# Value products of the second wide attention layer: the lower half made in the product-key layer and kept in device memory

## The edit

In the "keys" layer the lower column half of the values (two of the four products of a batch) is no longer computed. All sixteen of these products are computed in the product-key layer, one for each of its tiles, after the transposes of head 5, into bank 6; ScalarE copies the result after the sigmoid of head 7. Four tiles are gathered in the upper half of `W1ALL` and stored to device memory with one DMA (1 MB), and the context of the next four tiles is loaded behind it. The "keys" layer loads a batch's half (256 KB) into `VW`.

```diff
+    def values_sync(sp, ctxT_v):
+        sp.dma_start(ctx_group, ctxT_v[:, 0:GROUP]).then_inc(v_ctx_in, 16)
+        for g in range(GROUPS):
+            sp.wait_ge(v_low, V_LOW + TPG * (g + 1))
+            sp.dma_start(keys_values[g * GROUP:(g + 1) * GROUP, :].rearrange("(t p) n -> p t n", p=P), VS)\
+              .then_inc(v_stored, 16)
+            if g + 1 < GROUPS:
+                sp.dma_start(ctx_group, ctxT_v[:, (g + 1) * GROUP:(g + 2) * GROUP]).then_inc(v_ctx_in, 16)
...
 # TensorE, product-key layer
+        def ahead(last_, i, t):
+            if t == 0:
+                pe.wait_ge(v_ctx_in, V_CTX + 16 + 4 * i)
+            if last_ > 0:
+                pe.wait_ge(act_ready[1], 2 * i + 3)
+            pe.matmul(bank[6][:], ctx_group[:, t * P:(t + 1) * P], WV3[:, 0:GROUP],
+                      start=True, stop=True).then_inc(v_made, 1)
...
                 last.then_inc(wT_done, 1)
+                if h == 5:
+                    ahead(last_, i, t)
                 if h == 0:
                     pe.wait_ge(act_ready[1], 2 * i + 2)
+                    if first > 0:
+                        pe.wait_ge(v_low, V_LOW + i)
...
 # ScalarE, product-key layer, behind the eight heads of a tile
                 if h == 6 and last_ > 0:
                     lowered(first + 1, i + 1, t + 1)
+            act.wait_ge(v_made, V_MADE + i + 1)
+            if t == 0 and first > 0:
+                act.wait_ge(v_stored, V_STORED + 4 * i)
+            act.activation(VS[:, t, :], bank[6][:], ACT.Copy).then_inc(v_low, 1)
...
 # ScalarE, start of the third attention layer
                 act.wait_ge(w_in[layer_of[A.kind]], 16 * 9)
+                act.wait_ge(v_stored, V_STORED + 16 * GROUPS)
...
 # SyncE, "keys" layer
+        def load_values(sp, b, half_):
+            cols = slice(half_ * GROUP, (half_ + 1) * GROUP)
+            sp.dma_start(VW[:, :, cols], keys_values[bass.ds(b * SEQ, SEQ), cols].rearrange("(k p) n -> p k n", p=P))\
+              .then_inc(v_in[half_], 16)
...
+                if A.kind == "keys":
+                    load_values(sp, 0, 0)
                 with sp.Fori(0, BATCH - 1) as b:
                     sp.wait_ge(ctx_ready, A.ctx + b + 1)
                     sp.dma_start(ctxT_in[:], ctxT_v[:, bass.ts(b + 1, SEQ)]).then_inc(ctx_in, 16)
+                    if A.kind == "keys":
+                        sp.wait_ge(w_av, A.pairs + PAIRS * b + 4)
+                        load_values(sp, b + 1, 0)
...
 # TensorE, wide layers: the weighted values
-                if u == 0:
+                if A.kind == "keys":
+                    if u < 2:
+                        pe.wait_ge(v_in[0], V_IN[0] + 16 * (b + 1))
+                    pe.wait_ge(w_v_out, A.values + 2 * b + min(u, 1) + 1)
+                elif u == 0:
                     pe.wait_ge(w_v_out, A.values + 4 * b + 3)
...
 # TensorE and VectorE, wide layers: a step
-                if u < 3:
+                if A.kind == "keys":
+                    if u in (1, 2):
+                        values(b, u + 1, heads_so_far)
+                elif u < 3:
                     values(b, u + 1, heads_so_far)
                 elif more:
                     values(b + 1, 0, heads_so_far)
```

More of the change, by code:

```diff
@@ L203, in build @@
         w_av, w_ot = sem("w_av"), sem("w_ot")
+        v_in, V_IN = [ctx_all_in], (16,)
+        v_ctx_in, V_CTX = nat_in, 16 * BATCH
+        v_stored, V_STORED = x_in, 16
         w_qk, w_qk_out, w_v, w_v_out = sem("w_qk"), sem("w_qk_out"), sem("w_v"), sem("w_v_out")
@@ L263, in build @@
         S["routed_out"] = nc.dram_tensor("routed_out", [SLOTS * P, D], F32).ap()
-        S["W1ALL"] = W1ALL
+        S["W1ALL"], S["WV3"] = W1ALL, WV3
+        keys_values = nc.dram_tensor("keys_values", [TOKENS, GROUP], F32).ap()
+        S["keys_values"] = keys_values
+        S["v_sems"] = v_ctx_in, v_stored
+        S["v_counts"] = V_CTX, V_STORED
         ffn = feed_forward(nc, ctx, sb, sem, S, w)
@@ L303, in _ @@
                     ffn.clear_routed(sp)
+                    ffn.values_sync(sp, ctxT_v)
                     if len(plan) > layer_of["ffn2"]:
@@ L962, in norm @@
                 if not known_below(b, 1):
-                    pe.wait_ge(w_v_out, A.values + 4 * b)
+                    if A.kind == "keys":
+                        pe.wait_ge(w_v_out, A.values + 2 * b)
+                    else:
+                        pe.wait_ge(w_v_out, A.values + 4 * b)
                 for i in range(TPB):
@@ L987, in values @@
                     pe.wait_ge(w_ln_out, A.batches + b + 1)
+                elif A.kind == "keys":
+                    pe.wait_ge(w_ln_out, A.batches + b + 1)
+                    pe.wait_ge(w_v_out, A.values + 2 * b + v - 2)
                 else:
@@ L1039, in weighted @@
                         pe.wait_ge(w_ln_out, A.batches + b + 2)
-                    elif u >= 2:
+                    elif u >= 2 and A.kind == "rows":
                         pe.wait_ge(w_v_out, A.values + 4 * b + 3 + u)
@@ L1086, in wide_tensor @@
             queries_keys(0, 0)
-            values(0, 0, None)
+            if A.kind == "rows":
+                values(0, 0, None)
             queries_keys(0, 1)
@@ L1194, in values @@
                 half_, kt = v // 2, v % 2
-                dve.wait_ge(w_v, A.values + 4 * b + v + 1)
+                dve.wait_ge(w_v, A.values + (4 * b + v if A.kind == "rows" else 2 * b + v - 2) + 1)
                 if not known_below(b, 1):
@@ L1260, in step @@
                     penalty(b + 1)
-                if u < 3:
+                if A.kind == "keys":
+                    if u in (1, 2):
+                        values(b, u + 1)
+                elif u < 3:
                     values(b, u + 1)
@@ L1295, in wide_vector @@
             queries_keys(0, 0)
-            values(0, 0)
+            if A.kind == "rows":
+                values(0, 0)
             wide_parts(dve, step)
@@ L1515, in feed_forward @@
     routed_x, routed_out, W1ALL = S["routed_x"], S["routed_out"], S["W1ALL"]
+    WV3, keys_values = S["WV3"], S["keys_values"]
+    v_ctx_in, v_stored = S["v_sems"]
+    V_CTX, V_STORED = S["v_counts"]
+    VS = W1ALL[:, TOKENS:2 * TOKENS].rearrange("p (t n) -> p t n", t=TPG)
     zrow = sb("zrow", [P, D])
@@ L1524, in feed_forward @@
     more_W1 = sb("more_W1", [P, SLOTS - 16, 256])
+    ctx_group = more_W1[:].rearrange("p a b -> p (a b)")[:, 0:GROUP]
     W1R += [more_W1[:, n, :] for n in range(SLOTS - 16)]
@@ L1588, in feed_forward @@
     sh_down, sh_out, sh_added = sem("sh_down"), sem("sh_out"), sem("sh_added")
+    v_made, v_low, V_MADE, V_LOW = up_done[0], act_ready[0], 4 * GROUPS, 4 * GROUPS
     class Programs:
@@ L1908, in tensor1 @@
         steps1(pe, step)
+        pe.wait_ge(v_low, V_LOW + TILES)
         prepare_tensor(pe)
@@ L2705, in feed_forward @@
     F.prepare_squares, F.ternary, F.abs_sums, F.abs_total = prepare_squares, ternary, abs_sums, abs_total
+    F.values_sync = values_sync
     F.clear_routed, F.routed_sync, F.gather_routed = clear_routed, routed_sync, gather_routed
```

## The program it belongs to

```python
# fourth attention: 16 heads of 64, keys and values from the context, which never changes
v = _split_heads(ctx_1024 @ Wv)                  # Wv: 128 x 1024
attn = softmax(q @ k.T / sqrt(64) + mask)
hidden = (attn @ v).transpose(...).reshape(B, S, 1024) @ Wo
...
# second feed-forward: two sets of 32 keys per head, 8 heads, the 8 best sums of 32 x 32
sim = einsum('pbnhk', q, keys_p)
scores, idx = top_k(sim, 8)
sc, pk = top_k(scores[0][..., :, None] + scores[1][..., None, :], 8)
hmid = sigmoid(sc) * gelu(x @ down[indices])
out = einsum(hmid, up[indices])
```

## The kernel as it stood

| | before |
|---|---|
| time, median of 3 runs | 1469.32 us (1468.84 to 1473.71) |
| the profiled execution's own time | 1468.57 us |
| its span in the profile | 1466.8 us |
| busy: PE / DVE / ACT / POOL | 89% / 67% / 59% / 48% of the span |
| chain that ended last, by engine | PE 66%, DVE 13%, ACT 8%, issue 7%, POOL 4%, DMA 1% |
| DMA, mean | 21 GB/s |

### One profiled run, no edit

The page is one execution under the profiler, slowest core; times in us unless marked ns, Lnnn a source line. Parts: engine busy times, 40 slices in busy tenths (PEclk is TensorE's granted clock), DMA queues, the critical chain, the costliest instruction groups (busy, mean ns, idle before and its releaser), DMA issues.

```text
span 1466.8 us, 30541 instructions
## 1 busy us (share of the span) xinstructions
PE 1304.3 (89%) x9638; PEld 930.1 (63%) x9638; DVE 986.1 (67%) x3505; ACT 872.7 (59%) x1860; POOL 711.0 (48%) x968
## 2 busy tenths in 40 slices
PE   5998899999999778888887888859799999998998
PEld 2554457777777567777774455537577777776665
DVE  6567377667766689988985555523666667665566
ACT  3666556666666577877864666513566666664421
POOL 5442045555454399999983333041654444543300
PEclk9999999999999989999999999979899999999999
DMA  2007000000000200000000000052000000000000
GB/s 74 16 19 273 10 8 5 1 2 4 4 4 4 85 1 1 1 1 0 1 1 1 1 2 1 2 153 82 21 7 4 4 4 4 4 0 1 1 15 15
DMA packets 25758, 30.61 MB, mean 21 GB/s; under 512 B 4144, under 2 KB 21824, under 8 KB 25152
## 3 DMA queue, kind: packets, MB, share of 16 engines
q1 hardware_dynamic: 23056, 25.87, 5.5%
q0 software_dynamic: 1024, 2.10, 0.5%
q10 hardware_dynamic: 1584, 1.44, 0.4%
HBM read 24.29 MB, written 5.11 MB: 20 GB/s over the span
## 4 chain that ended last, share of the span: by engine, by line
PE 66%; DVE 13%; ACT 8%; issue 7%; POOL 4%; DMA 1%; DVEq 0%; ACTq 0%; SPq 0%; POOLq 0%
PE bank L1011 8%; PE bank L1046 8%; PE bank L1024 6%; PE bank L998 4%; PE bank L977 4%; DVE sb_both L2065 4%; PE bank L978 3%; PE bank L990 3%; PE bank L435 3%; PE bank L492 2%; ACT sb_KM L652 2%; ACT bank L1959 2%; PE bank L2582 2%; PE bank L2098 2%; PE bank L2099 2%
## 5 line engine op out<-in xcount | busy, mean ns | idle before, releaser
L1315 POOL TENSOR_TENSOR sb_both<-sb_both,sb_winv 128x512 f32<-128x512 f32 x256 | 261.0, 1041 | 321.6 <-DVE sb_winv L1227 321.6
L1117 ACT ACTIVATE sb_both<-sb_both,sb_wneg 128x256 f32<-128x256 f32 x512 | 253.0, 495 | 128.2 <-DVE sb_wneg L1221 128.2
L1991 POOL TENSOR_TENSOR sb_KM<-sb_OT 128x1024 f32<-128x1024 f32 x128 | 240.1, 1912 | 17.6 <-DVE sb_QT L2031 7.2
L1221 DVE CUSTOM_DVE_ANT_0 sb_both<-bank,sb_pen 128x256 f32<-128x256 f32 x512 | 182.1, 420 | 0.0
L1879 PE MATMUL bank<-sb_ident,sb_both 128*128 128x128 f32 x1024 | 137.8, 286 | 45.9 <-DVE sb_both L2065 23.6
L2065 DVE SCALAR_TENSOR_TENSOR sb_both<-sb_KM,sb_best,bank 128x1024 f32<-128x1024 f32 x128 | 158.6, 1273 | 14.4 <-ACT bank L1959 13.7
L1959 ACT ACTIVATE bank<-sb_KM 128x1024 f32<-128x1024 f32 x128 | 130.1, 1024 | 48.0 <-DVE sb_both L2065 32.7
L1879 PEld LDWEIGHTS bank<-sb_ident,sb_both 128*128 128x128 f32 x1024 | 119.4, 147 | 59.5 <-DVE sb_both L2065 33.0
L1024 PE MATMUL bank<-sb_ident,sb_both 128*128 128x128 f32 x1024 | 134.9, 275 | 16.8 <-DVE sb_QT L1234 14.4
L1024 PEld LDWEIGHTS bank<-sb_ident,sb_both 128*128 128x128 f32 x1024 | 118.8, 142 | 36.0 <-issue 22.3
L1011 PE MATMUL bank<-sb_KM 64*128 64x256 f32 x1024 | 130.1, 394 | 0.0
(11 more groups left out here) (319 smaller groups left out, 2543.8 us busy)
## 6 DMA issues: line engine op xcount, KB each, us to landing
sb_ctxT_in<-in_ctxT SPq DMA_DIRECT2D x24, 128.0 KB
routed_x<-sb_zrow SPq DMA_DIRECT2D x1, 1472.0 KB, 10.0
sb_W1ALL<-routed_x SPq DMA_DIRECT2D x5, 256.0 KB, 4.8
routed_out<-sb_both SPq DMA_DIRECT2D x5, 256.0 KB, 2.3
sb_XO<-in_ctx SPq DMA_DIRECT2D x8, 128.0 KB, 2.0
sb_WKQ<-in_WKQ SPq DMA_DIRECT2D x1, 1024.0 KB, 8.9
sb_F<-in_F SPq DMA_DIRECT2D x1, 1024.0 KB
sb_W1ALL<-in_ctxT SPq DMA_DIRECT2D x1, 1024.0 KB, 6.0
```

The lines of the kernel that those rows point to most:

```text
L1117: last = act.activation(p, p, ACT.Exp, scale=-1.0, bias=wneg[:, t % 4, h, i:i + 1], accum_out=wsum[:, t % 4, h, i:i + 1])
L1221: dve.tensor_tensor_reduce(PRW[:, t % 4, h, i, :], s[:, h, i, :], mask, -1.0, BIG, ALU.add, ALU.min, wneg[:, t % 4, h, i:i + 1]).then_inc( ...
L1315: pool.tensor_tensor(p, p, winv[:, t % 4, :, i:i + 1].broadcast_to([P, 2, SEQ]), ALU.mult).then_inc(w_norm, 1)
L1991: pool.tensor_tensor(dst, s[:, h, 0, :].unsqueeze(2).broadcast_to([P, NK, NK]), s[:, h, 1, :].unsqueeze(1).broadcast_to([P, NK, NK]), ALU. ...
```

## Forecast, written ahead of the run

TensorE was taken to bound the last wide layer (39.60 of 40 us busy), GpSimd to be busiest in the product-key layer (56.61 of 60). Sum: 1469.3 - 14 + 4 - 2 = 1457.3 us; predicted 1457, 1448 to 1465 in 8 of 10 cases.

## On the chip

The edit hardly moved the run time (+0.44%).

The changed kernel takes 1478.11 us, the median of 20 runs (1469.69 to 1481.30), beside 1469.96 us for 20 runs of the kernel before on the same chip. The ratio, which is taken over all runs, is 1.0044 with a 95% interval of 1.0032 to 1.0057: about 6.5 us slower (the two medians alone are 8.2 us apart). Forecast were 1457 us.

What follows compares the result with a forecast made beforehand.

Steps and rivals of the forecast that it cites:

- The gain of 14 us in the last wide layer: Last wide layer, bound by TensorE: sixteen value products leave, 16.4 us at most at 1.02 us each, taken as 14 us.
- A few gaps will open: Last wide layer: with overlapping neighbouring matmuls, the reason for taking 14 us instead of 16.4 us; no gap was named.
- The 3 us charged for the copy between the sigmoids: Product-key layer: ScalarE's 0.6 us copy makes the second sigmoid about 0.3 us late; charged 0.2 us a tile, 3 us in all.
- The credit of 2 us for the clock: Product-key layer: one more product a tile narrows TensorE's gaps, where its clock drops (0.92); 2 us gained.
- the product was said to fall into TensorE's gaps: Product-key layer: the added product of about 1.02 us a tile falls into TensorE's gaps.
- The way to no gain that was named: Product-key layer: late product stalls ScalarE, sixteen tiles grow 1 us each, about 1470 us; chances 0.05 within 0.3%, 0.04 slower.
- The 1 us for the last store: End of the product-key layer: 1 us charged for the last store before the next layer.

## Review

### Why the prediction was wrong

The change made the kernel about 6.5 us slower (1478.11 beside 1469.96 us in the median, ratio 1.0044), where 12 us faster was forecast. The main cause: in the product-key layer ScalarE's copy stands between two sigmoids and waits, in order, for a product that TensorE makes late in a tile behind a fall of its clock. That turns single slow tiles into rows of them, seven of about 16.6 us instead of three. With the product-key layer's half of the change alone the kernel took 1480.28 us beside 1471.58 us (ratio 1.0059). The last wide layer gave back little: its half alone measured 0.9988.

**The gain of 14 us in the last wide layer** was the term most mis-sized, and two steps of it failed. The first is the price. The forecast took 1.75 us for the two products of a batch. What they are worth is 1.37 us: with VectorE's batch statistics moved out of the way in both kernels, a batch took 37.61 us with four products and 36.24 us with two. A product starts about 0.87 us before what follows it, but the matmuls beside it come closer together where it stands (a query product is followed by the key product after 0.43 us behind a value product, after 0.53 us without one), so its absence gives back less; sixteen are 11 us. The second is the next limit. TensorE, 99% busy before, met it at once: its second transposes of step 0 waited 1.08 us for a copy that VectorE does behind 1.5 us of batch statistics; with a value product in between they had waited 0.40 us. The 0.68 us that this wait grew by is half of the 1.37, and a batch shrank by 0.68 us only (37.82 to 37.14). "A few gaps will open" was forecast, without naming the one that did. Eight batches of 0.68 us are 5.4 us; the layer was 4.4 us shorter in the profile, and the half of the change in this layer alone, with a stand-in for the loaded values, took 1469.41 us, about 2 us less than the kernel before (ratio 0.9988, 0.9968 to 1.0008). With the statistics moved behind the copies, and product and copy of the other layer moved out of the way, the layer took 314.9 us and the kernel 1464.23 us.

**The 3 us charged for the copy between the sigmoids** had a true mechanism and no price of its own. The second sigmoid did come 0.24 us late for VectorE, about as forecast (0.3 us). Where six idle products kept TensorE's clock up (1.00 over the layer), the same lateness stayed, and tiles took 15.56 us as in the kernel before.

**The credit of 2 us for the clock** had the wrong sign, and here the overlap was wrong: the product was said to fall into TensorE's gaps. The granted clock over the layer was 0.92 before and 0.92 after, but a fall costs more. In a tile behind a fall TensorE is about 1 us behind: there the product started 3.3 to 3.5 us after the tile's first sum, in the others mostly 2.0 to 2.4 us. The kernel before makes a short fall good in TensorE's own waits; its three slow tiles each held a longer one (0.57 or 0.58 of the clock over 8 us, against 0.79 over 8 us behind a short fall). After, the product takes that room, and three engines pass the delay on: ScalarE waited for the product in 11 of 16 tiles (5.8 us in all), once behind each fall after the first tile; VectorE waited 0.86 us for the second sigmoid, and TensorE 2.25 us (1.48 before) for the next transposes. In seven of ten such waits its clock fell again. Four kernels tell that it takes both, with the last wide layer's half of the change in all of them: neither product nor copy 0.9988; the copy alone 1.0000; the product in place and the copy a few operations later 0.9971; both in place 1.0044. The loads and stores are the same in the last two. With a short product in the long one's place, everything else the same, it was 0.9985. Slow tiles in these profiles: 0, 1, 0, 7 and 1.

The Trainium skill, "TensorE: Matmul & The Clock Gate", section "A second HAM failure mode: psum-queue depth-cycling", tells of a kernel in which TensorE idles briefly between groups of matmuls and swings between its two rates, paying for each change. This trace agrees: 0.92 of the clock in this layer, with waits of 1.5 to 2.3 us, and 1.00 where idle products fill them. The same page of the Trainium skill, section "Architectural detail: the array is 16× 32×32, not 1× 128×128", says that ScalarE takes its queue strictly in order. The trace agrees, with the next sigmoid standing behind the copy while that waited 0.54 us.

**The way to no gain that was named** (product late, ScalarE still, each tile 1 us longer, 1470 us) was this mechanism, without the clock. It was given too small a chance: the slack was read in one tile, without the delay that a fall brings; it held in seven tiles, not sixteen, and the smaller gain elsewhere did the rest.

**The 1 us for the last store** was not seen: from the last sum's start to the third attention layer's first product 9.2 us passed, 9.6 us before.

What stays open: the size of the loss. The half in the product-key layer alone measured 1.0059 (1.0036 to 1.0083), 8.7 us. Its layer took 256.0 us, 5.7 us more than in the profile of the kernel before (250.3 us, three slow tiles) and 9.2 us more than where the same unchanged layer had no slow tile (246.8 us); how the executions of the kernel before divide between these was not seen. What sets how long a fall lasts is not shown either.

### What to carry to other kernels

Before moving work into the gaps of a tight pipeline, ask what the gaps are for: TensorE's were the room in which it caught up after its clock fell. An evacuation that an in-order engine does between two operations of the critical loop should come so late that its product is long done; moving the copy alone turned 1.0044 into 0.9971. And a removed operation can have been the spacer for another engine: look at which wait stands behind it before counting its duration as gain (here that wait grew from 0.40 to 1.08 us).

### What was not expected of the hardware

Six idle bfloat16 products a tile (1.46 us), which compute nothing, made the kernel before 0.2% faster (ratio 0.9980, 0.9965 to 0.9994). In its profile the granted clock of the product-key layer was 1.00, the upper level of 2.4 GHz, instead of 0.92. At the program's start nine of them, 4.02 us without a pause, did not help: eight matmuls that take 1.14 us at full rate still took 2.09 us at 20.12 us. How long TensorE stays at the lower rate there differs between profiles (the kernel before, which has no such products, had left it by 15.75 us; others only by 32.3 us), and no run here shows what ends it.
